# Start of an eight-core attention kernel: order of the first loads, norm weight spread by TensorE, first k product ahead of x^T

**Profile.** The page is one execution under the profiler, slowest core; times in us unless marked ns, Lnnn a source line. Parts: engine busy times, 40 slices in busy tenths (PEclk is TensorE's granted clock), DMA queues, the critical chain, the costliest instruction groups (busy, mean ns, idle before and its releaser), DMA issues.

```text
span 195.4 us, 2476 instructions; the slowest of 8 cores (189.9 to 195.4 us)
## 1 busy us (share of the span) xinstructions
PE 168.6 (86%) x889; PEld 134.4 (69%) x889; DVE 141.8 (73%) x162; ACT 126.1 (65%) x212; POOL 55.8 (29%) x53
## 2 busy tenths in 40 slices
PE   6739999899999999999998189997059999899994
PEld 2237768687788888888885068785048856599954
DVE  0457466889999898899999067996037679887562
ACT  2244777999879979969680484994093462789120
POOL 2700412003003006002400020195069829737010
PEclk9975999999999999999999859999658999999999
DMA  5989999999999999999404999998993000000001
GB/s 149 222 275 358 330 332 334 332 305 307 315 303 350 340 328 338 319 345 334 166 0 122 268 295 309 359 306 117 280 364 161 0 0 5 0 0 3 0 0 55
DMA packets 7932, 42.64 MB, mean 218 GB/s; under 512 B 1136, under 2 KB 1392, under 8 KB 3312
## 3 DMA queue, kind: packets, MB, share of 16 engines
q1 hardware_dynamic: 7920, 42.49, 68.7%
HBM read 42.22 MB, written 0.26 MB: 217 GB/s over the span
## 4 chain that ended last, share of the span: by engine, by line
PE 43%; DMA 21%; DVE 19%; ACT 9%; issue 4%; SPq 1%; DVEq 0%; ACTq 0%
DMA raw<-in_wkv 10%; DVE w_lo L867 9%; PE pK L556 7%; DMA raw<-in_w 7%; PE pY L556 7%; DMA row_b<-in_lnw 5%; ACT w_hi L383 5%; PE pV L556 4%; PE pQ L556 4%; PE pX L797 2%; PE pX L579 2%; ACT Pr L418 2%; PE pY L821 1%; PE pS L600 1%; PE pA L615 1%
## 5 line engine op out<-in xcount | busy, mean ns | idle before, releaser
L867 DVE TENSOR_TENSOR w_lo<-raw,w_hi 128x2048 fp32r<-128x2048 f32 x32 | 77.2, 2428 | 17.1 <-ACT w_hi L383 17.0
L383 ACT ACTIVATE w_hi<-raw 128x2048 fp32r<-128x2048 f32 (+2 forms) x39 | 69.0, 1780 | 24.3 <-DMA raw<-in_w 16.9
L346 POOL TENSOR_TENSOR pb<-pb,mb 128x512 f32<-128x512 f32 x8 | 17.4, 2172 | 101.3 <-DMA pb<-in_pos_bias 101.3
L338 POOL TENSOR_TENSOR w_lo<-raw,w_hi 128x512 fp32r<-128x512 f32 (+1 forms) x16 | 21.7, 1379 | 14.1 <-ACT w_hi L383 14.1
L418 ACT ACTIVATE Pr<-S,nmax 128x128 f32<-128x128 f32 x32 | 12.4, 394 | 4.9 <-DVE nmax L923 4.9
L556 PE MATMUL pY<-w_hi,aT_hi 128*128 128x512 f32 x16 | 6.4, 539 | 8.5 <-ACT aT_hi L383 8.5
L556 PE MATMUL pK<-w_hi,cT_hi 128*128 128x512 f32 (+1 forms) x36 | 11.2, 436 | 0.0
L556 PE MATMUL pK<-w_lo,cT_hi 128*128 128x512 f32 (+1 forms) x36 | 10.4, 415 | 0.2 <-DVE w_lo L867 0.2
L556 PE MATMUL pK<-w_hi,cT_lo 128*128 128x512 f32 (+1 forms) x36 | 10.3, 411 | 0.0
L556 PE MATMUL pV<-w_lo,cT_hi 128*128 128x512 f32 x32 | 8.9, 399 | 1.5 <-DVE w_lo L867 1.5
L556 PEld LDWEIGHTS pY<-w_hi,aT_hi 128*128 128x128 f32 x16 | 3.7, 258 | 9.2 <-ACT w_hi L383 8.7
(11 more groups left out here) (258 smaller groups left out, 356.3 us busy)
## 6 DMA issues: line engine op xcount, KB each, us to landing
raw<-in_w SPq DMA_DIRECT2D x32, 1024.0 KB, 11.2
pb<-in_pos_bias SPq DMA_DIRECT2D x8, 256.0 KB, 10.8
raw<-in_ffn_w SPq DMA_DIRECT2D x1, 1024.0 KB, 10.9
raw<-in_wq SPq DMA_DIRECT2D x1, 1024.0 KB, 17.9
raw<-in_wo SPq DMA_DIRECT2D x1, 1024.0 KB, 16.2
raw<-in_w1T SPq DMA_DIRECT2D x1, 1024.0 KB, 16.3
raw<-in_wkv SPq DMA_DIRECT2D x1, 768.0 KB, 18.9
y<-in_x SPq DMA_DIRECT2D x1, 256.0 KB, 3.7
```

What stands on the lines that cost most here:

```text
L338: ins = pool.tensor_tensor(part(piece, 1)[:, c * n:(c + 1) * n], src[:, c * n:(c + 1) * n], part(piece, 0)[:, c * n:(c + 1) * n].bitcast(F ...
L346: pool.tensor_tensor(bias, bias, mb[:, :].unsqueeze(1).to_broadcast([P, GH, P]), ALU.add)\
L383: act.activation(dst, src, ACT.Copy).then_inc(said, 1)
L867: dve.tensor_tensor(dst, src, hi.bitcast(F32), ALU.subtract).then_inc(said, 1)
```

**Old kernel.**

| | us |
|---|---|
| median of three runs | 196.51 (195.93 to 197.48) |
| the profiled execution, its own time | 197.2 |
| its span on the slowest core (core 3) | 195.4 |
| spans of the eight cores | 189.9 to 195.4 |
| busy on core 3: PE / DVE / ACT / POOL | 168.6 / 141.8 / 126.1 / 55.8 |
| core 3's mean granted TensorE clock | 0.939 |

**Computes.**

```python
def _L0_xattn_ref(hidden_states, key_value_states, mask, position_bias, ln_weight, w_q, w_k, w_v, w_out):
    x = _rmsnorm(hidden_states, ln_weight)          # 128 x 512 on each core
    h_q = (x @ w_q.T).reshape(b, lq, H, DH)         # H = 32 heads of DH = 128
    h_k = (key_value_states @ w_k.T).reshape(b, lk, H, DH)
    h_v = (key_value_states @ w_v.T).reshape(b, lk, H, DH)
    score = einsum('bqhd,bkhd->bhqk', h_q, h_k) + position_bias[None]
    score = where(m, softmax(where(m, score, -inf)), 0.0)
    attn = einsum('bhqk,bkhd->bqhd', score, h_v).reshape(b, lq, H * DH)
    return hidden_states + attn @ w_out.T

x = x + _L0_xattn_ref(_layernorm(x), ctx_4096, mask, position_bias, ln_weight, w_q, w_k, w_v, w_out)
x = x + _L0_ffn_ref(_layernorm(x), L0_ffn_weight)                       # int8-quantised, 512 x 512
x = x + _L1_xattn_ref(_layernorm(x), ctx_4096, ctx_4096, Wq, Wk, Wv, Wo)  # 32 heads of 16, 8 kv heads
x = x + _L1_ffn_ref(_layernorm(x), lora_A, lora_B, W, bias, lora_weights)
```

**Modification.** The context is loaded first and x second. The norm weight is loaded as one row into one partition, where it was loaded into all 128; TensorE multiplies a row of ones by it, which spreads it over the partitions of bank pA, and VectorE reads it there. The first q piece is issued ahead of the mask. The first k piece is rounded and subtracted in quarters with semaphores of their own, and its product (project_k0) stands before the transposes of x and waits for each quarter. The 22 dummy matmuls are split into 10 before the spread and 14 behind it, and GpSimd sets the ones at its start.

```diff
--- before.py
+++ after.py
@@ -66,7 +66,7 @@
 
 
 
-KEEP_START = 22
+KEEP_START = [10, 14]
 KEEP_UNITS = [0, 1, 0]
 KEEP_TAIL = [7, 1]
 
@@ -166,7 +166,8 @@
         pb_in = [sem(f"pb_in{i}") for i in range(2)]
         lora_in, loraw_in, bias_in = [sem(n) for n in ("lora_in", "loraw_in",
                                                                       "bias_in")]
-        stored = sem("stored")
+        stored, lnw_spread = sem("stored"), sem("lnw_spread")
+        k0_hi, k0_lo = sem("k0_hi"), sem("k0_lo")
         hi_sem = {e: sem(f"hi_{e}") for e in ("act", "dve")}
         lo_sem = {e: sem(f"lo_{e}") for e in ("dve", "pool")}
         c_hi, c_lo = sem("c_hi"), sem("c_lo")
@@ -207,13 +208,17 @@
             return raw_in[i % N_RAW], 16 * (i // N_RAW + 1)
 
         def place(sems, engine_of, piece):
-            same = [p for p in SPLIT_PIECES if engine_of(p) == engine_of(piece)]
+            same = [p for p in SPLIT_PIECES[1:] if engine_of(p) == engine_of(piece)]
             return sems[engine_of(piece)], same.index(piece) + 1
 
         def hi_ready(piece):
+            if piece == ("k", 0):
+                return k0_hi, DC
             return (w1_hi, DC) if piece[0] == "w1" else place(hi_sem, hi_on, piece)
 
         def lo_ready(piece):
+            if piece == ("k", 0):
+                return k0_lo, DC
             return (w_rounded, 1) if piece[0] == "ffn" else place(lo_sem, lo_on, piece)
 
         def slot_free(piece):
@@ -262,13 +267,13 @@
                        {"wkv": wkv, "ffn": ffn_w, "wq1": wq1, "wo1": wo1, "w1": w1T}[piece[0]])
                 sp.dma_start(source(piece), src).then_inc(raw_in[i % N_RAW], 16)
 
+            sp.dma_start(craw[:, :, :], ctxT).then_inc(c_in, 16)
             sp.dma_start(y[:, :], x).then_inc(x_in, 16)
-            sp.dma_start(craw[:, :, :], ctxT).then_inc(c_in, 16)
             load(("k", 0))
-            sp.dma_start(row_b[:, :], lnw.partition_broadcast(P)).then_inc(lnw_in, 16)
+            sp.dma_start(row_b[0:1, :], lnw.unsqueeze(0)).then_inc(lnw_in, 16)
             load(("v", 0))
+            load(("q", 0))
             sp.dma_start(mask8[:, :].bitcast(U32), mask).then_inc(mask_in, 16)
-            load(("q", 0))
             for piece in PIECES[3:]:
                 load(piece)
                 if piece[0] == "k" and piece[1] > 1:
@@ -305,6 +310,7 @@
                 pool.wait_ge(ve_done, i + 1)
                 pool.tensor_tensor(rs[i][:, :], ve[i][:, :], mhalf[:, :], ALU.pow).then_inc(rs_done, 1)
 
+            pool.memset(ones[:, :], 1.0).then_inc(ones_set, 1)
             pool.wait_ge(half_set, 1)
             power(0)
             pool.wait_ge(mse_done, 1)
@@ -313,7 +319,6 @@
             pool.wait_ge(h_done, 1)
             pool.tensor_tensor(y[:, :], y[:, :], h, ALU.add).then_inc(y_init, 1)
 
-            pool.memset(ones[:, :], 1.0).then_inc(ones_set, 1)
             pool.memset(v1[:, :, HD1:HV], 1.0).then_inc(v1_ones, 1)
 
             pool.memset(block8[:, :], 1.0).then_inc(block_chain, 1)
@@ -429,7 +434,10 @@
 
             act.wait_ge(c_in, 16)
             copy(cT[0][:, :, :], craw[:, :, :], c_hi)
-            hi(("k", 0))
+            act.wait_ge(*landed(("k", 0)))
+            for c in range(DC):
+                cols = slice(c * GC, (c + 1) * GC)
+                copy(part(("k", 0), 0)[:, cols], source(("k", 0))[:, cols], k0_hi)
             act.wait_ge(xt_done, 1)
             copy(xT[0][:, :, :], pX[:, :].rearrange("p (c n) -> p c n", c=DC), x_hi)
             hi(("v", 0))
@@ -574,6 +582,17 @@
                     stat, stat_lo = cT, (c_lo, 1)
                 product(bank[:, :], stat, weights((m, g)), done[m], stat_lo, lo_ready((m, g)), meanwhile=meanwhile)
 
+            def project_k0():
+
+                w = weights(("k", 0))
+                for t, (a, b) in enumerate(TERMS):
+                    pe.wait_ge(*((c_hi, 1), (c_lo, 1), (c_lo, 1))[t])
+                    for c in range(DC):
+                        pe.wait_ge((k0_hi, k0_hi, k0_lo)[t], c + 1)
+                        mm = pe.matmul(pK[:, :], cT[a][:, c, :], w[b][:, c, :], start=(t == 0 and c == 0),
+                                       stop=(t == 2 and c == DC - 1))
+                mm.then_inc(done["k"], 1)
+
             def transposes(bank, src, said):
                 for i in range(GH):
                     mm = pe.transpose(bank[:, i * P:(i + 1) * P], src(i), ident[:, :])
@@ -643,16 +662,23 @@
                     .then_inc(lora_done, 1)
 
             pe.wait_ge(ident_done, 2)
-            for _ in range(KEEP_START):
-                pe.matmul(pA[:, :].rearrange("p (i n) -> p i n", i=GH), identb[:, :],
-                          identb[:, :].unsqueeze(1).to_broadcast([P, GH, P]), start=True, stop=True)
+            def warm(n):
+                for _ in range(n):
+                    pe.matmul(pV[:, :].rearrange("p (i n) -> p i n", i=GH), identb[:, :],
+                              identb[:, :].unsqueeze(1).to_broadcast([P, GH, P]), start=True, stop=True)
+
+            warm(KEEP_START[0])
+            pe.wait_ge(ones_set, 1)
+            pe.wait_ge(lnw_in, 16)
+            pe.matmul(pA[:, :], ones[0:1, :], row_b[0:1, :], start=True, stop=True).then_inc(lnw_spread, 1)
+            warm(KEEP_START[1])
+            project_k0()
             pe.wait_ge(xn_done, 1)
             transposes(pX, lambda c: xn[:, c * P:(c + 1) * P], xt_done)
-            project("k", 0)
+            project("v", 0)
 
             pe.wait_ge(y_init, 1)
             pe.matmul(pY[:, :], ident[:, :], y[:, :], start=True, stop=False)
-            project("v", 0)
             transpose_k(0)
             project("q", 0)
             project("k", 1)
@@ -898,9 +924,12 @@
             dve.tensor_scalar(h, y[:, :], mv[0][:, 0:1], rs[0][:, :], ALU.subtract, ALU.mult).then_inc(h_done, 1)
             dve.wait_ge(h_done, 1)
             dve.wait_ge(r2_done, 1)
-            dve.wait_ge(lnw_in, 16)
-            dve.scalar_tensor_tensor(xn[:, :], h, r2[:, :], row_b[:, :], ALU.mult, ALU.mult).then_inc(xn_done, 1)
-            split(("k", 0))
+            dve.wait_ge(lnw_spread, 1)
+            dve.scalar_tensor_tensor(xn[:, :], h, r2[:, :], pA[:, :], ALU.mult, ALU.mult).then_inc(xn_done, 1)
+            for c in range(DC):
+                cols = slice(c * GC, (c + 1) * GC)
+                dve.wait_ge(k0_hi, c + 1)
+                sub_hi(part(("k", 0), 1)[:, cols], source(("k", 0))[:, cols], part(("k", 0), 0)[:, cols], k0_lo)
             dve.wait_ge(x_hi, 1)
             sub_hi(xT[1][:, :, :], chunked(pX), xT[0][:, :, :], x_lo)
             split(("v", 0))
```

**Forecast.** The prediction took a chain of waits, not TensorE's work, to bound the start. A gain of 1.3 us or a loss of 2 us, by the clock, and about 1 us saved in the queue nearly cancelled: 196.6 us, range 194.0 to 199.2.

**Effect.** The edit cost 2.3% of the run time.

The changed kernel took 200.51, 200.82 and 202.16 us in the three executions compared, against 195.93, 196.51 and 197.48 us for the kernel before; the ratio is 1.023, with a 95% interval of 1.013 to 1.033. It is slower. (The medians over the first four executions of each are 202.48 and 197.0 us.) In some executions of either kernel the cores of one die or of both ran at a lower granted clock and the time was longer, so the ratios leave those out, and of two experiments beside which the kernel before ran only in that way (both parts undone, the gap filled) only the first 40 us are read.

What follows compares the result with a forecast made beforehand.

Steps and rivals of the forecast that it cites:

- a chain bounds the start: At the start, a chain of waits and not TensorE's work binds: xn waits 4.72 us for the norm weight.
- its shift goes through to the end: After the start, engines and transfers follow with little slack, so a shift reaches the end nearly whole.
- the weight row would land at about 9: In the load queue, the row stands behind x, the context and the first k piece, landing at about 9 us.
- The idle time after ten warm-ups: On TensorE before the spread: ten warm-ups end near 5.6 us, then over 3 us of idle time.
- the clock staying up: From spread to v at full clock: x^T at about 15.7, v done near 21.4 instead of 22.67, 1.3 us gained.
- the case of the falling clock: From warm-ups to v: warm-ups at 0.43 us each, x^T near 18.7, v done near 24.6, 2 us lost.
- the idle gap between x^T and v: On TensorE ahead of v: a new gap of 2.5 us that may cost the clock once more, no price given.
- k's start: On TensorE after the warm-ups: the first k product starts near 15.5 us if the clock falls.
- the two cases nearly cancel: Over the whole kernel: 1.3 us gained or 2 us lost, by the clock, give no change, 196.6 us.
- The way to be slower that the prediction named: At the start: clock falls before the row lands, v held behind a late x^T, 199 us; slower had chance 0.26.

Runs made afterwards that it cites:

- both parts undone: The changed kernel with v's split ahead of x^T and all 22 warm-ups ahead of the spread: first score at 29.6 us; time at the end left open.
- the gap filled: The changed kernel with eleven more warm-up matmuls between the transposes of x and v's product: v took 3.52 to 3.54 us, first score at 36.3 us.

**Why the prediction was wrong.**

**The cause.** The change put TensorE's first k product, and fourteen warm-up matmuls, ahead of the transposes of x. ScalarE and VectorE still split the first v piece behind x^T in their programs. So x^T was copied at 19.6 us instead of 13.9 (median of the cores), ScalarE stood idle for 6.97 us, and v's rounding began at 20.1 instead of 14.5; TensorE in turn waited 2.48 us for v, lost its clock and ran v in 4.6 us instead of 3.3. The first score came 6.5 us late, of which 4.0 us reached the end of the first attention. What shows it: with v's split alone moved ahead of x^T, which stayed as late as it was, the first score came 1.7 us late and no longer 6.5, and the ratio to the kernel before fell from 1.023 to 1.006. The warm-ups are the other part: with all of them ahead of the spread and v's split left behind x^T, x^T came at 16.4, the first score 2.4 us late, and the ratio was 1.012.

**That a chain bounds the start, and that its shift goes through to the end, was right in direction,** but not nearly whole: 6.5 us at the first score were 4.0 at the end of the attention (4.6 and 3.3 on the slowest cores). About 1 us went into one wait of ScalarE for a transfer, 6.1 us before and 5.1 after in the median; the rest was not traced. From there to the last statistics on VectorE both kernels took 33.0 us.

**That the weight row would land at about 9 was right in time and not in place.** The prediction had it behind the first k piece. On the slowest core it landed at 9.3, and the k piece released ScalarE only at 10.4; on all eight cores the spread began ahead of k's rounding. The Trainium skill, page "DMA: Bandwidth & Descriptors", section "Queues, rings and completion order", states that each DMA engine takes descriptors in ring order while completion is not first in, first out. The trace agrees: the row, 2 KB, took 7.1 us from its issue to landing with larger loads issued ahead of it, and still landed before the piece issued ahead of it.

**The idle time after ten warm-ups was foreseen, its outcome was not.** The prediction had the warm-ups end near 5.6 and over 3 us of idle time (measured on the slowest core: 5.61 and 3.81), and then gave the clock staying up as much weight as its falling. It fell on all eight cores, between 8.0 and 10.1 us, on four of them after the spread had begun. On the slowest core the granted clock went to 0.50 in the idle time and came back at about 14.9, after 5.5 us of work. The Trainium skill, page "TensorE: Matmul & The Clock Gate", section "What's actually happening", says that "the default state is throttled, and activity releases the throttle". The trace agrees for this stretch: 0.50 with no work, 1.00 after it.

**The failed step is the sum in the case of the falling clock: 2 us lost, with v done near 24.6.** On the slowest core v was done at 26.5 and pY, the product that starts the residual sum, at 27.3; the kernel before had both done at 22.7. So 4.7 us were lost, not 2, and three terms make up nearly all of the difference. pY took 0.86 us ahead of v before; the change put it behind v, and a sum that stops at v leaves it out. The prediction named the idle gap between x^T and v but put no price on it: v ran at half clock, which cost 1.0 us (4.5 us of product against 3.5 with eleven dummy matmuls in that gap, and 3.53 on the one core that kept its clock). And x^T came at 19.5, 0.8 us later than the 18.7 forecast. That k's start came close (15.5 forecast, 16.0 measured) is partly luck: the spread took 2.04 us at half clock where 0.5 was put down (1.12 even at full clock), and the fourteen warm-ups took 4.85 us where 0.43 us each would make 6.0, since the clock came back before they ended.

**That the two cases nearly cancel was wrong,** and with it the time of 196.6 us and the range up to 199.2. The clock fell, so there was no gain to set against the loss, and the gain forecast for a clock that stays up was not seen either. With all warm-ups ahead of the spread in the changed kernel, the clock stayed up through k and v on one core: v was done at 20.96, sooner than the 21.4 forecast, but the first score came at 31.5, no sooner than the median of 31.4 before, with pY now behind v. On four of the eight cores k ran partly at half clock there, and on the other four it took 3.8 to 3.9 us, not 2.8, at the pace at which its quarters were rounded; the ratio was 1.012. The kernel of before with only k moved ahead of x^T, all 22 warm-ups at the start, was slower too, at a ratio of 1.007: v waits behind x^T there as well.

**The way to be slower that the prediction named is the one that came.** It put the clock falling before the row lands, with v held behind a late x^T, at 199 us, and gave a slower kernel a chance of 0.26. The mechanism was as named; the executions compared took 200.5 to 202.2 us.

**The gain was in the part that got least attention.** The loads and the spread alone, with x^T still ahead of k, brought the first score 1.7 us sooner than before, and two executions of 194.1 and 195.3 us, where the fastest of the kernel before beside them took 196.1. With v's split moved ahead and the warm-ups at the start, k ahead of x^T kept that gain at the first score (29.6 us against 31.4); its effect at the end was not settled.

**What to carry to other kernels.**

When a product is moved ahead on one engine, look at what the other engines' programs hold behind the step that it delays: here the price was ScalarE's next piece, which needed nothing of x^T and, with its split moved ahead, was taken up 6.6 us sooner. Dummy matmuls that keep the clock belong where the engine would wait anyway; placed behind a wait and ahead of real work they are on the path, at half clock the more so. And where a new order leaves a gap in TensorE's work, price the work behind it at both clock levels.

**What the hardware showed that was not expected.**

The clock fell in an idle time of 2.48 us: TensorE was busy up to 19.5, the granted clock was 0.88 in the stretch from 21 to 22 and 0.50 from 22, with v's product just starting. On three other cores it fell only after the product had begun, and on one of the eight, with the same idle time of 2.48 us, it did not fall at all (v's product took 3.53 us there). With all 22 warm-ups ahead of the spread, an idle time of 1.51 us between the spread and k was followed on the slowest core by a granted clock of 1.00 from 10 to 11 us and of 0.50 from 12 to 13, about 1 us into k's product: there the clock fell although work had begun.
